# An attention stage with its rotations cut into three whole operations, and a norm stage with buffers for all batches

**Profiler page.** The page is one execution under the profiler, slowest core; times in us unless marked ns, Lnnn a source line. Parts: engine busy times, 40 slices in busy tenths (PEclk is TensorE's granted clock), DMA queues, the critical chain, the costliest instruction groups (busy, mean ns, idle before and its releaser), DMA issues. The chain is left out here.

```text
span 4210.1 us, 56777 instructions
## 1 busy us (share of the span) xinstructions
PE 3030.8 (72%) x13196; PEld 2077.0 (49%) x13196; DVE 2770.9 (66%) x5618; ACT 2177.8 (52%) x4411; POOL 2996.6 (71%) x3425
## 2 busy tenths in 40 slices
PE   4288898888898898432804999989988999202880
PEld 2134444444444443232701787777777788202770
DVE  4288888888888888652721777667667777412762
ACT  3355555555555555341501777767767777402650
POOL 5388898888888889665515878878879875465550
PEclk8589998999889999756955999999999999556995
DMA  9354443444444444453631010111111101422763
GB/s 146 100 130 104 104 105 95 102 99 101 106 102 106 101 104 102 115 163 103 222 99 49 23 34 23 27 31 28 27 25 26 34 22 24 143 73 88 230 215 91
DMA packets 287877, 380.95 MB, mean 90 GB/s; under 512 B 30100, under 2 KB 250133, under 8 KB 277541
## 3 DMA queue, kind: packets, MB, share of 16 engines
q1 hardware_dynamic: 237180, 311.98, 29.4%
q10 hardware_dynamic: 32872, 43.67, 3.1%
q0 software_dynamic: 17472, 21.66, 1.7%
HBM read 269.71 MB, written 82.86 MB: 84 GB/s over the span
## 5 line engine op out<-in xcount | busy, mean ns | idle before, releaser
L879 POOL TENSOR_TENSOR mb_dbu<-mb_du,mb_bb 128x375 f32<-128x375 f32 x1024 | 941.9, 941 | 135.2 <-DVE mb_hs L965 64.3
L830 ACT ACTIVATE mb_da<-mb_dt,mb_a_neg 128x375 f32<-128x375 f32 x1024 | 558.1, 568 | 336.8 <-DVE mb_hs L965 295.2
L2220 POOL TENSOR_TENSOR at_pr<-at_pr,at_gs 125x750 f32<-125x750 f32 x384 | 552.3, 1438 | 30.2
L2133 DVE TENSOR_TENSOR at_plo<-at_pt,at_phi 125x375 fp32r<-125x375 f32 x768 | 385.2, 543 | 265.3 <-ACT at_phi L2022 255.0
L720 PE MATMUL mb_py<-mb_hcd,mb_ident 128*128 128x375 f32 x1152 | 533.6, 551 | 27.2 <-DVE mb_hcd L957 27.2
L965 DVE TENSOR_TENSOR_SCAN mb_hs<-mb_da,mb_hs,mb_dbu 128x375 f32<-128x375 f32 x512 | 487.6, 983 | 13.2 <-ACT mb_da L830 6.9
L965 DVE TENSOR_TENSOR_SCAN mb_hs<-mb_da,mb_dbu 128x375 f32<-128x375 f32 x512 | 455.3, 924 | 58.4 <-ACT mb_da L830 26.9
L865 POOL TENSOR_TENSOR mb_hcp<-mb_hs,mb_cc 128x375 f32<-128x375 f32 x448 | 424.7, 948 | 92.2 <-DVE mb_hs L965 84.1
L2022 ACT ACTIVATE at_phi<-at_pt 125x375 fp32r<-125x375 f32 x768 | 331.7, 484 | 134.4 <-PE at_pt L1928 123.7
L2141 DVE TENSOR_REDUCE at_nm<-at_sc 125x1 f32<-125x750 f32 x384 | 356.8, 929 | 62.6 <-PE at_sc L1916 62.5
L957 DVE TENSOR_TENSOR mb_hcd<-mb_hs,mb_cb 128x375 f32<-128x375 f32 x576 | 301.7, 526 | 129.7 <-PE mb_cb L703 127.8
(11 more groups left out here) (242 smaller groups left out, 6270.1 us busy)
## 6 DMA issues: line engine op xcount, KB each, us to landing
mb_bb<-brow SPq DMA_DIRECT2D x128, 750.0 KB, 5.6
f_wb<-wsc SPq DMA_DIRECT2D x62, 1028.0 KB, 5.2
mb_cc<-brow SPq DMA_DIRECT2D x224, 187.5 KB, 3.3
wsc<-f_ws ACTq DMA_DIRECT2D x16, 1024.0 KB, 7.1
at_khh<-at_khh SPq DMA_DIRECT2D x64, 187.5 KB, 2.5
at_kll<-at_kll SPq DMA_DIRECT2D x64, 187.5 KB, 2.9
f_xg<-xs SPq DMA_DIRECT2D x62, 193.5 KB, 5.4
f_wf<-in_f_W ACTq DMA_DIRECT2D x32, 256.0 KB, 5.7
```

Of the source, the lines that this page charges most:

```text
L830: nc.scalar.activation(da[:, j % DA, 0:H], dt[:, d, c, k * H:(k + 1) * H], ACT.Exp, scale=a_neg[:, d, c, n:n + 1]).then_inc(da_ready, 1)
L879: nc.gpsimd.tensor_tensor(dbu[:, j % 4], du[:, d, c, k * H:(k + 1) * H], bb[:, g % 4, n % BN], ALU.mult).then_inc(dbu_ready, 1)
L2133: nc.vector.tensor_tensor(plo[dst], pt[0:T, g, 0:3 * T].rearrange("p (k t) -> p k t", k=3), phi[dst], ALU.subtract).then_inc(lo_ready, 1)
L2220: nc.gpsimd.tensor_tensor(pr[:, u % 3], pr[:, u % 3], gs[:, c:c + 1].to_broadcast([T, L]), ALU.mult).then_inc(scaled, 1)
```

**Starting point.**

| what | value |
|---|---|
| median of 3 executions | 4203.0 us (4200.02 to 4204.32) |
| profiled execution: its own time, and its span | 4211.87 us, 4210.1 us |
| mean granted TensorE clock | 0.852 of full speed |
| busy, share of the span | PE 72%, DVE 66%, ACT 52%, POOL 71% |
| first and last maximum (L2141), start | 2318.0 us, 3555.1 us |

**Task.**

```python
h = h + ffn0(layernorm(h))            # its last addition is done in the norm stage
h = h + attn(layernorm(h))

def attn(x):                          # HEADS = 8, DIM_HEAD = 64
    q, k, v = split(x @ w_qkv)        # to (batch, head, token, 64)
    q, k = rope(q, cos, sin), rope(k, cos, sin)
    a = softmax(q @ k.T * 64 ** -0.5)
    out = (a @ v) * sigmoid(x @ w_gates + b_gates)
    return out @ w_out + b_out

def rope(x, cos, sin):                # pairs of channels are rotated
    x1, x2 = x[..., 0::2], x[..., 1::2]
    return interleave(x1 * cos - x2 * sin, x1 * sin + x2 * cos)
```

**Patch.**

- Attention, rotations: each tile of queries or keys is now rotated in three operations of 125x512: times the cosine into `roped`, times a signed sine in place in `raw`, and the sum of `roped` and `raw` read with its halves swapped. The sine table is stored with its signs, four times as wide. One operation goes to each of 36 units, where before three went to each of 24.
- `raw` has three tiles in turn, where before it had one for queries and one for keys.
- Output tiles: VectorE adds each one from the accumulator straight to the residual; ScalarE's copy to `ob` and GpSimd's addition over the whole batch are gone. GpSimd adds the output bias to the residual at unit 30 (before: at unit 10 of the following batch).
- Norm: eight sets of buffers, where before there were four.

```diff
@@ -976,7 +976,7 @@
 def stage_norm(nc, a, stage, h_in, added, xT_s, res_s):
-    S = 4
+    S = B
     with ExitStack() as ctx:
         m = Mem(nc, ctx, stage)
         ident = m.sb("ident", [128, 128])
...
@@ -1695,11 +1695,10 @@
         w_g, b_g = m.sb("w_g", [D, HEADS]), m.sb("b_g", [T, HEADS])
         w_o = m.sb("w_o", [2 * DH, HEADS, D])
         b_o = m.sb("b_o", [T, D])
-        cos, sin = m.sb("cos", [T, NT, DH // 4]), m.sb("sin", [T, NT, DH // 4])
+        cos, sin = m.sb("cos", [T, NT, DH // 4]), m.sb("sin", [T, NT, DH])
         ident = m.sb("ident", [128, 128])
         xT = m.sb("xT", [D, L])
-        raw = m.sb("raw", [T, 2, HEADS, DH])
-        tmp = m.sb("tmp", [T, HEADS, DH // 2])
+        raw = m.sb("raw", [T, 3, HEADS, DH])
         roped = m.sb("roped", [T, 2, NT, 2, HEADS, DH])
         v = m.sb("v", [T, 2, NT, HEADS, 2 * DH], F32R)
         q2 = m.sb("q2", [2 * DH, 2, L + 2], F32R)
...
@@ -1710,7 +1709,7 @@
         nm, rs, ri, gs = (m.sb(n, [T, 4]) for n in ("nm", "rs", "ri", "gs"))
         gt, ge = m.sb("gt", [T, NT, HEADS]), m.sb("ge", [T, NT, HEADS])
         gate = m.sb("gate", [T, 2, NT, HEADS])
-        res, ob = m.sb("res", [T, NT, D]), m.sb("ob", [T, NT, D])
+        res = m.sb("res", [T, NT, D])
         sc = [m.ps(f"sc{s}") for s in range(2)]
         pt = m.ps("pt")
         po = m.ps("po", (128, 512))
...
@@ -1723,9 +1722,9 @@
         hi_ready, lo_ready = m.sem("hi_ready"), m.sem("lo_ready")
         po_done, po_free, pv_done, out_evac = m.sem("po_done"), m.sem("po_free"), m.sem("pv_done"), m.sem("out_evac")
         pp_done, pp_free, pp_act = m.sem("pp_done"), m.sem("pp_free"), m.sem("pp_act")
-        roped_ready, rope_step = m.sem("roped_ready"), m.sem("rope_step")
+        roped_ready, cos_done, sin_done = m.sem("roped_ready"), m.sem("cos_done"), m.sem("sin_done")
         gt_ready, ge_ready, gate_step, gate_ready = m.sem("gt_ready"), m.sem("ge_ready"), m.sem("gate_step"), m.sem("gate_ready")
-        res_step, stored = m.sem("res_step"), m.sem("stored")
+        res_biased, stored = m.sem("res_biased"), m.sem("stored")
         N_W = 7
...
@@ -1834,7 +1833,7 @@
                 sp.dma_start(xT[:], xT_s[b]).then_inc(x_loaded, 16)
             def store(b):
-                sp.wait_ge(res_step, 2 * b + 2)
+                sp.wait_ge(out_evac, NT * b + NT)
                 sp.dma_start(rows_of(h_out, b), res[:]).then_inc(stored, 16)
             def load_res(b):
...
@@ -1992,9 +1991,10 @@
             def project(n, na, b, par, k, part):
                 act.wait_ge(pp_done, n + 1)
                 if part < 2:
-                    if not (isinstance(b, int) and b == 0 and k == 0):
-                        act.wait_ge(roped_ready, 2 * (NT * b + k) - 1 + part)
-                    nc.scalar.activation(raw[:, part].rearrange("p h c -> p (h c)"), pp[0:T, :], ACT.Copy,
+                    if not (isinstance(b, int) and b == 0 and 2 * k + part < 3):
+                        act.wait_ge(roped_ready, 2 * (NT * b + k) + part - 2)
+                    nc.scalar.activation(raw[:, (2 * k + part) % 3].rearrange("p h c -> p (h c)"), pp[0:T, :], ACT.Copy,
                                          scale=-SCALE if part == 0 else 1.0).then_inc(pp_act, 1)
                     act.wait_ge(pp_act, na + 1)
                     act.sem_inc(pp_free, 1)
...
@@ -2033,18 +2033,12 @@
                                          accum_out=rs[:, u % 4:u % 4 + 1]).then_inc(exped, 1)
                 def evac(kind, x, tiles, at):
-                    if kind == "v" and NT - 1 not in tiles:
+                    if kind == "o" or NT - 1 not in tiles:
                         return
                     act.wait_ge(po_done, at + 1)
-                    if kind == "v":
-                        hd, g = x // 2 % HEADS, x % 2
-                        nc.scalar.activation(oT[:, hd, g * H:(g + 1) * H], po[:, 0:H], ACT.Copy).then_inc(pv_done, 1)
-                        act.wait_ge(pv_done, GROUPS * q + x + 1)
-                    else:
-                        if x == 0 and not (isinstance(q, int) and q == 1):
-                            act.wait_ge(stored, 16 * (q - 1))
-                        nc.scalar.activation(ob[:, x], po[0:T, 0:D], ACT.Copy).then_inc(out_evac, 1)
-                        act.wait_ge(out_evac, NT * (q - 1) + x + 1)
+                    hd, g = x // 2 % HEADS, x % 2
+                    nc.scalar.activation(oT[:, hd, g * H:(g + 1) * H], po[:, 0:H], ACT.Copy).then_inc(pv_done, 1)
+                    act.wait_ge(pv_done, GROUPS * q + x + 1)
                     act.sem_inc(po_free, 1)
                 for u in range(UNITS):
...
@@ -2063,15 +2057,7 @@
                             if place == 1 and u < UNITS + LAG:
                                 hi(u - LAG)
                             for kind, x, tiles, at in po_uses(q + 1, u - UNITS, place, False, True):
-                                if kind == "v":
-                                    evac(kind, x + GROUPS, tiles, at)
-                                else:
-                                    if x == 0:
-                                        act.wait_ge(stored, 16 * q)
-                                    act.wait_ge(po_done, at + 1)
-                                    nc.scalar.activation(ob[:, x], po[0:T, 0:D], ACT.Copy).then_inc(out_evac, 1)
-                                    act.wait_ge(out_evac, NT * q + x + 1)
-                                    act.sem_inc(po_free, 1)
+                                evac(kind, x + GROUPS, tiles, at)
             turns(turn)(act)
...
@@ -2133,6 +2119,17 @@
                         nc.vector.tensor_tensor(plo[dst], pt[0:T, g, 0:3 * T].rearrange("p (k t) -> p k t", k=3),
                                                 phi[dst], ALU.subtract).then_inc(lo_ready, 1)
+                def add_tile(b, kind, k, at):
+                    if kind == "v":
+                        return
+                    if k == 0:
+                        dve.wait_ge(res_biased, b + 1)
+                    dve.wait_ge(po_done, at + 1)
+                    nc.vector.tensor_tensor(res[:, k], po[0:T, 0:D], res[:, k], ALU.add).then_inc(out_evac, 1)
+                    dve.wait_ge(out_evac, NT * b + k + 1)
+                    dve.sem_inc(po_free, 1)
                 for u in range(UNITS):
                     U = UNITS * q + u
                     c = u % 4
...
@@ -2142,13 +2139,21 @@
                     if not first or u >= 1:
                         invert(u - 1)
                     steps.get(2 * u, nothing)()
+                    for kind, x, tiles, at in po_uses(q, u, 0, first):
+                        add_tile(q - 1, kind, x, at)
                     if not first or u >= LAG:
                         lo(u - LAG)
+                    for kind, x, tiles, at in po_uses(q, u, 1, first):
+                        add_tile(q - 1, kind, x, at)
                     steps.get(2 * u + 1, nothing)()
                 if not more:
                     invert(UNITS - 1)
-                    for u in range(UNITS, UNITS + LAG):
-                        lo(u - LAG)
+                    for u in range(UNITS, UNITS + 8):
+                        for place in range(2):
+                            if place == 1 and u < UNITS + LAG:
+                                lo(u - LAG)
+                            for kind, x, tiles, at in po_uses(q + 1, u - UNITS, place, False, True):
+                                add_tile(q, kind, x, at)
             turns(turn)(dve)
...
@@ -2156,35 +2161,27 @@
         def _(pool):
             make_identity(nc, pool, ident, ident_made)
             pool.wait_ge(w_loaded, 16 * N_W)
-            OPS = 4
-            def rope(b, par, k, part, third):
-                n = NT * b + k
-                def quarters(ap):
-                    return ap.rearrange("p h (r c) -> p h r c", r=2)
-                wide = [T, HEADS, 2, DH // 4]
-                c = cos[:, k].unsqueeze(1).unsqueeze(1).to_broadcast(wide)
-                s = sin[:, k].unsqueeze(1).unsqueeze(1).to_broadcast(wide)
-                x1, x2 = quarters(raw[:, part, :, 0:DH // 2]), quarters(raw[:, part, :, DH // 2:])
-                out = roped[:, par, k, part]
-                base = 2 * OPS * n + OPS * part + 2 * third
-                if third == 0:
+            def rope(b, par, k, part, op):
+                n, s = 2 * (NT * b + k) + part, (2 * k + part) % 3
+                x, out = raw[:, s], roped[:, par, k, part]
+                if op == 0:
                     pool.wait_ge(pp_act, raw_count(b, k, part))
-                m0, m1, op, dst = ((c, s, ALU.subtract, out[:, :, 0:DH // 2]), (s, c, ALU.add, out[:, :, DH // 2:]))[third]
-                if third:
-                    pool.wait_ge(rope_step, base)
-                nc.gpsimd.tensor_tensor(quarters(dst), x1, m0, ALU.mult)
-                nc.gpsimd.tensor_tensor(quarters(tmp[:]), x2, m1, ALU.mult).then_inc(rope_step, 1)
-                pool.wait_ge(rope_step, base + 1)
```

(41 more changed lines are left out.)

**Forecast.** The prediction took GpSimd as the bound in attention where rotations run, TensorE elsewhere and after the change. Its terms, 61 + 20 - 8 + 24 = 97 us saved, gave 4106 us, range 4065 to 4150 us.

**Effect.** The kernel now needs 1.4% less time.

| | before | after |
|---|---|---|
| median of 4 executions | 4203.7 us (4200.0 to 4208.5) | 4147.6 us (4136.7 to 4148.4) |
| span of the profiled execution | 4210.1 us | 4145.4 us |
| attention, first to last maximum | 1237.1 us | 1175.7 us |
| norm, first to last addition of y (L1048) | 78.5 us | 77.8 us |

The ratio is 0.986, with a 95% interval of 0.9841 to 0.9879: 51 to 67 us faster. The two traces differ by 64.7 us. Of that, 61.4 lie between the first and the last maximum of attention. The rest is small: the first maximum comes 4.9 us earlier (2.6 of them already there when the norm issues its first load, and 0.7 from the norm), the last output store follows the last maximum 1.8 us sooner (25.9 us after it, before 27.7), and the stages behind attention took 3.4 us more.

The account below looks back on a forecast made before the run.

Parts of the forecast that it names:

- the term for the rotations: Attention: rotation of a tile from 4.4 to 3.9 us on GpSimd, cycle of six units to 18.3 us, 61 us saved.
- the terms for the output path and for the norm: Attention's residual additions: 20 us gained less 8 lost; norm's loads issued early with more buffer sets: about 24 us gained.
- case of a slower kernel: Attention: about 4240 us if long swapped-reading operations took half as much again, GpSimd over 21 us a cycle; slower: 0.04.
- the waits "in which TensorE starves": Attention: ScalarE's projection copies wait for a rotation, starving TensorE; the third buffer removes this; no separate size given.
- forecast 20 less 8 us: Attention: one GpSimd residual addition goes, the other finds slack, 20 us gained; VectorE's queue at batch turns loses 8.
- forecast 24 us from eight buffer sets: Norm: four buffer sets hold back loads, VectorE waits 29.2 us; issuing all early saves about 24 us, until bandwidth limits.

**Why the change was faster, and why the sum was too large.**

The forecast was 4106 us, within 4065 to 4150; measured were 4147.6, 2.4 us inside the slow edge. The direction held, and so did the mechanism of the largest term, GpSimd's time. Of the 97 us forecast, the term for the rotations held in size, and the terms for the output path and for the norm, 36 us together, came to nothing; that the time still fell into the range is owed to its width. The forecast's case of a slower kernel, at about 4240 us, doesn't quite add up: a cycle of 21.1 us is 1.35 more than before, 57 us in 42 cycles, and with the other 36 us gained it gives about 4224. It didn't arise, as the long operations took what was estimated.

**The main cause: GpSimd's time per cycle of six units.** GpSimd was the bound where rotations run, and the change shortened its time there. In the cycle read before the change it waited for nothing but its own results. Before, a tile's rotation cost it 4.90 us from start to start, and the six scalings of a cycle 1.66 us each: 2 x 4.90 + 6 x 1.66 = 19.76, and the cycle was 19.74. With whole operations a tile costs 3.75 us, which makes 17.46; the cycles were 17.4 to 18.4 us, and TensorE was busy for 16.3 to 17.2 us of them, so that it is now nearly as much of a bound. With the new output path alone attention took 1237.7 us from its first to its last maximum, with the whole change 1175.7: 62.0 us for rotations and buffer together. The forecast was 61, from a new cycle of 18.3 us. That sum was right, with its estimate of 1.29 us for an operation (measured 1.28), though not cycle by cycle: it counted six cycles a batch alike, but against the kernel with the new output path alone the first stayed at 25.1 us, with TensorE busy for 24.5 of them, and the one with the output bias gave 2.3 us (21.5 to 19.2) instead of 1.45.

**Where in GpSimd's time the gain lies.** The forecast put it into fewer and longer operations, 4.4 us to 3.9 a tile. That was one part of two. With six operations kept, but two in each of three units, and three buffers, a tile cost 4.26 us and the cycle was 18.48. So of the 1.15 us that the change saves on a tile, 0.64 came with the new order and 0.51 with three operations in place of six. In the old order GpSimd waited for its own last result after every addition, 0.16 to 0.25 us each time in the cycle read, and the next operation started 0.89 to 0.99 us after it where unheld ones start 0.68 us apart; in the new one a scaling mostly stands between two operations that depend on each other. The forecast saw these gaps (18.16 us busy of 19.75) and did not price them as a gain of their own.

How the gain of the whole kernel divides between the two is not settled. In its trace the kernel with six operations in the new order took 1198.4 us for attention, which would leave 39.3 of the 62.0 us to the order and 22.7 to the fewer operations. But the traced execution was its fastest of six (4133.2 us, the others 4153.3 to 4176.1). By all its executions it was only about 20 us (12 to 28) faster than the kernel before, where the whole change gave 59 (51 to 67), and then the fewer operations would make the larger part. Three operations in the old order were not run.

A kernel without GpSimd's waits for itself was not run either. The Trainium skill, GPSIMD Engine Reference, section Instruction dispatch, says that consecutive GpSimd instructions are no barrier between that engine's cores, and asks for a wait on the producer's semaphore where an instruction reads partitions that a different core wrote just before. No run here shows whether the waits could go.

**The third buffer.** The forecast had it remove the waits "in which TensorE starves". Alone it gained nothing: with rotations as before and three buffers, the copies' waits for a rotation were gone (51.1 us in 600 us before) and the ratio to the kernel before was 0.999 (0.9977 to 1.0003; the output path, which that kernel had too, alone gave 1.0005). But it can't be left out: with two buffers and the rotation spread over three units the cycle was 21.44 us with GpSimd busy for 17.04, and the kernel took 4245.7 us, 1.4% more than the kernel before on its chip. It makes the spread possible, and pays only through it.

**The output path: forecast 20 less 8 us, measured none** (with the output path alone changed, a ratio of 1.0005, interval 0.9992 to 1.0019). The step that failed is that GpSimd's two old additions to the residual stood in the stretch that it saturates. They stood in the first cycle of a batch, beside the output tiles, where TensorE is busy for 25.90 of 26.51 us: taking them out shortened that cycle by 1.45 us (26.51 to 25.06) where 4.0 us of work had gone, and a wait of 2.47 us for VectorE came in their place. The bias that stays was moved to unit 30, into a cycle that is saturated, and made it 1.8 us longer (19.7 to 21.5). The two cancel. What VectorE's additions cost by themselves, the 8 us of the forecast, was not separated.

**The norm: forecast 24 us from eight buffer sets, measured 0.7 in the traces and none in a run.** With four sets put back into the changed kernel the ratio to the kernel before was 0.9859, with eight 0.986. The step that failed was to read VectorE's wait for loads as a wait for buffers. The eight waits add up to 58.0 us, of which the last four make 29.2, so the first four, which never lacked a buffer, make 28.8; and SyncE's row of issues before the change had only one gap, ahead of the fifth load:

```profile
2153.07 3.64 SPq L1008 DMA_DIRECT2D n_y<-ys  x1
2160.04 2.99 SPq L1007 DMA_DIRECT2D n_h<-h  x1
```

Closing that gap of 3.3 us took 0.4 us off the norm (105.5 us from its first load's issue to the first load behind it, and 105.1 after the change). VectorE waited for loads that had been issued and were still on their way. With half the loads on a second queue the rate stayed at 99 GB/s while both loaded, and the norm took 101.6 us. The Trainium skill, DMA: Bandwidth & Descriptors, section Issuing engines are not separate DMA queues, says the same: transfers of all issuing engines share the same 16 DMA engines, and a second issuer saves issue time only. The trace agrees, with 99 GB/s from one queue and from two. But the 16 engines were not full at that rate: their mean busy share was 0.37, and 0.62 where 203 GB/s moved. What limits the loads stays open.

**What to carry to other kernels.**

Measure an engine that is the bound from the start of one operation to the start of the next, and not by its busy time: put other work between two operations of it that depend on each other, and give the tile in between the buffers for its longer life. Before counting work that leaves a saturated engine, look whether it is saturated just there, and where the rest of it is moved. When an engine waits for loads, see first whether the issuing queue has gaps and whether the transfers run at a constant rate; more buffers can only close gaps, and here closing one of 3.3 us gave 0.4. And before a gain is divided by one trace, compare the time of that execution with the median of its kernel.

**What the runs showed of the hardware.**

- GpSimd's elementwise time grew from 0.73 us at 256 columns to 1.28 at 512 and 1.82 to 1.84 at 768, whether an input was repeated over heads, whole, or read with its halves swapped by a negative step. The scaling by one value per partition was quicker: 1.44 us at 750.
- In the norm, loads in rows of 512 bytes ran at 99 to 104 GB/s for as long as they ran alone, with the 16 DMA engines busy for 0.36 to 0.37 of the time. The slices near 200 GB/s fall on the stores of the transposed tiles, in rows of 3,000 bytes: in the kernel with two load queues ScalarE had issued three of them by 2151.9, 2167.7 and 2184.0 us, and the slices of 205, 205 and 207 GB/s begin at 2151, 2168 and 2184 us. That the length of the rows is the reason was not tried; those stores also differ in leaving from 128 partitions, where the loads fill 125.
